# A masked maximum per head on VectorE in place of mask matmuls and one maximum over several heads

## What was changed

The mask matmuls and their two bf16 operands go. A float32 row of 512 columns, the 128 columns of the diagonal mask and then zeros, is built once at the start. VectorE runs, for each head of a unit, one `tensor_tensor_reduce`: it adds the mask row to the scores, multiplies by -1, writes this back over the scores in PSUM and takes the minimum into one column of `negmax`. A unit of two heads has two of these instead of one reduction, a unit of four heads has four. The score matmul now starts its own sum.

```diff
--- before.py
+++ after.py
@@ -150,8 +150,7 @@
 
         xall = sb("xall", [P, B * NT, C])
         cst = sb("cst", [P, NCONST])
-        ident_bf = sb("ident_bf", [P, P], BF16)
-        mask_bf = sb("mask_bf", [P, P], BF16)
+        mask_row = sb("mask_row", [P, T])
         sel = sb("sel", [P, (NP - 1) * P], F32R)
         wa = sb("wa", [P, 4, C])
         wa_hi = sb("wa_hi", [P, 2, C], F32R)
@@ -487,16 +486,11 @@
                 heads_of = [heads[i:i + per_bank] for i in range(0, len(heads), per_bank)]
                 banks = [a[:, T * i:T * i + len(js) * pitch].rearrange("p (j k) -> p j k", k=pitch)
                          for i, js in enumerate(heads_of)]
-                for bank, js in zip(banks, heads_of):
-                    nc.tensor.matmul(bank[:, :, 0:P], ident_bf[:, :],
-                                     mask_bf[:, :].unsqueeze(1).broadcast_to([P, len(js), P]),
-                                     start=True, stop=False, skip_group_check=True)
                 if u == 0:
                     pe.wait_ge(kq_in[g], b * (16 * GROUP_DMAS) + 16 * GROUP_DMAS)
                 for bank, js in zip(banks, heads_of):
                     last = nc.tensor.matmul(bank[:, :, 0:width], qd[0:ROWS, g, P * t:P * t + P],
-                                            km[0:ROWS, g, js[0]:js[-1] + 1, P * t:T],
-                                            start=False, stop=True, skip_group_check=True)
+                                            km[0:ROWS, g, js[0]:js[-1] + 1, P * t:T], start=True, stop=True)
                 last.then_inc(scores_ready, 1)
 
             def shift_rows(b, g):
@@ -858,8 +852,8 @@
             act.wait_ge(q_scaled, 1)
             nc.scalar.activation(wa_hi[:, :, :], wa[:, 0:2, :], ACT.Identity).then_inc(attn_weights, 1)
             act.wait_ge(const_in, 80)
-            nc.scalar.activation(ident_bf[:, :], cst[:, IDENT:IDENT + P], ACT.Identity).then_inc(small_hi, 1)
-            nc.scalar.activation(mask_bf[:, :], cst[:, MASK:MASK + P], ACT.Identity).then_inc(small_hi, 1)
+            nc.scalar.activation(mask_row[:, 0:P], cst[:, MASK:MASK + P], ACT.Identity).then_inc(small_hi, 1)
+            nc.scalar.activation(mask_row[:, P:T], cst[:, SEL:SEL + T - P], ACT.Identity, scale=0.0).then_inc(small_hi, 1)
             nc.scalar.activation(col[:, 5:6], col[:, 0:1], ACT.Identity, scale=col[:, 4:5]).then_inc(small_hi, 1)
             nc.scalar.activation(spare[:, 1, 0:P], cst[:, IDENT:IDENT + P], ACT.Identity, scale=0.0, bias=col[:, 2:3]
                                  ).then_inc(bv_spread, 1)
@@ -986,9 +980,12 @@
                 dve.wait_ge(scores_ready, n * NU + (u + 1))
                 width = T - P * t
                 pitch = 512 if width > 256 else width
-                src = ps_a[u % 2][:, 0:len(heads) * pitch].rearrange("p (h k) -> p h k", k=pitch)[:, :, 0:width]
-                nc.vector.tensor_reduce(negmax[:, g % 2, t, heads[0]:heads[0] + len(heads)], src, AX.X, ALU.max,
-                                        negate=True).then_inc(maxes_done, 1)
+                dve.sem_inc(wait_carrier[0], 1)
+                for i, j in enumerate(heads):
+                    head = ps_a[u % 2][:, i * pitch:i * pitch + width]
+                    last = nc.vector.tensor_tensor_reduce(head, head, mask_row[:, 0:width], -1.0, -MASKED,
+                                                          ALU.add, ALU.min, negmax[:, g % 2, t, j:j + 1])
+                last.then_inc(maxes_done, 1)
 
             def invert_sums(b):
 
@@ -1199,6 +1196,7 @@
             dve.wait_ge(x_rest, 16)
             norm_stats(0, 1, x_tile(1))
             normalise(0, 1, x_tile(1), xn, xn_ready)
+            dve.wait_ge(small_hi, 3)
             for u in range(NU):
                 maxima(0, 0, u)
             for u in range(NU // 2):
```

## What the kernel has to compute

```python
x = x + layernorm(attn(layernorm(x)))
# attn: B, T, C = 8, 512, 128; H = 16 heads of D = 8; CHUNK = 64
idx = arange(T); blk = idx // 64 * 64; qb, kb = blk[:, None], blk[None, :]
mask = (qb >= kb) & (idx[None, :] - idx[:, None] - 2 * (kb - qb) >= 1)
scores = einsum('bqhd,bkhd->bhqk', q, k) * attn_scale
scores = where(mask, -inf, scores)
attn = softmax(scores, axis=-1)
out = einsum('bhqk,bkhd->bqhd', attn, v).reshape(B, T, C) @ Wo.T + bo
...
x = x + layernorm(ffn(layernorm(x)))
```

## The kernel as it stood

| what | value |
|---|---|
| time, median of 3 | 637.0 us (636.8 to 640.47) |
| the profiled execution: its time, its span | 639.86 us, 637.9 us |
| mean granted TensorE clock, share of full | 0.947 |
| TensorE matmul busy | 575.9 us, 90% |
| VectorE busy | 461.9 us, 72% |
| ScalarE busy | 359.3 us, 56% |
| GpSimd busy | 306.8 us, 48% |
| chain that ended last | TensorE 56%, VectorE 18%, issue 9%, ScalarE 7%, GpSimd 5% |

### One profiled run, no edit

One profiled execution on the slowest core, in us unless ns is written; L12 is line 12 of the kernel. 1 busy time (PEld: TensorE's weight loads), 2 busy tenths in 40 slices (PEclk: granted clock), 3 DMA queues, 4 the chain that ended last, 5 costly groups with the idle time before them and its releaser, 6 DMA issues.

```text
span 637.9 us, 12163 instructions
## 1 busy us (share of the span) xinstructions
PE 575.9 (90%) x3466; PEld 372.7 (58%) x3466; DVE 461.9 (72%) x894; ACT 359.3 (56%) x642; POOL 306.8 (48%) x449
## 2 busy tenths in 40 slices
PE   3588999999999999999999998878998879999993
PEld 2355555555555555555565554446877568888882
DVE  2876666976976976976966866775697977767764
ACT  3056776676676676676676664535557345555551
POOL 5724444544544544544543543433564445555653
PEclk9679999999999999999999997859999979999997
DMA  8421322332332332332332333011102011011001
GB/s 255 114 40 20 84 65 60 83 96 59 82 94 58 82 94 58 82 94 58 83 94 59 83 104 111 17 50 55 33 1 83 0 51 49 1 50 49 16 2 33
DMA packets 29933, 41.45 MB, mean 65 GB/s; under 512 B 7344, under 2 KB 12112, under 8 KB 29776
## 3 DMA queue, kind: packets, MB, share of 16 engines
q1 hardware_dynamic: 29904, 41.11, 24.1%
HBM read 13.56 MB, written 14.94 MB: 45 GB/s over the span
## 4 chain that ended last, share of the span: by engine, by line
PE 56%; DVE 18%; issue 9%; ACT 7%; POOL 5%; DMA 2%; SPq 2%; ACTq 0%; DVEq 0%; POOLq 0%
PE ps_o L543 10%; PE ps_b L527 10%; PE ps_a L497 8%; PE ps_a L453 4%; PE ps_a L455 4%; PE ps_a L454 4%; DVE negmax L990 3%; PE ps_a L491 3%; DVE after L952 3%; DVE bst L942 2%; ACT pt L800 2%; PE ps_o L453 2%; PE ps_o L454 2%; PE ps_o L455 2%; POOL rstd L1305 2%
## 5 line engine op out<-in xcount | busy, mean ns | idle before, releaser
L800 ACT ACTIVATE pt<-ps_b 128x512 f32<-128x512 f32 (+1 forms) x352 | 190.6, 558 | 122.9 <-PE ps_b L527 118.4
L990 DVE TENSOR_REDUCE negmax<-ps_a 128x2 f32<-128x1024 f32 (+2 forms) x192 | 196.6, 1040 | 55.4 <-PE ps_a L497 52.8
L527 PE MATMUL ps_b<-qd,km 104*128 104x256 f32 (+3 forms) x512 | 156.3, 368 | 8.4 <-ACT pt L800 4.6
L527 PEld LDWEIGHTS ps_b<-qd,km 104*128 104x128 f32 x512 | 86.7, 198 | 88.2 <-ACT pt L800 43.1
L497 PE MATMUL ps_a<-km,qd 96*128 96x512 f32 (+1 forms) x352 | 131.0, 448 | 6.0 <-DMA km<-qk_split 6.0
L1428 POOL TENSOR_TENSOR km<-pt,km 128x512 fp32r<-128x512 f32 x72 | 93.4, 1298 | 87.3 <-ACT km L890 86.2
L1328 POOL TENSOR_SCALAR_AFFINE_SELECT pt<-pt 64x512 f32<-64x512 f32 x128 | 88.3, 690 | 71.7 <-ACT pt L800 51.7
L543 PE MATMUL ps_o<-pt,vaug 128*32 128x512 f32 (+3 forms) x1024 | 99.0, 462 | 1.7 <-POOL pt L1333 1.7
L883 ACT ACTIVATE pt<-ps_a,b13c 128x512 f32<-128x512 f32 x72 | 49.2, 685 | 62.1 <-PE ps_a L455 61.9
L1223 DVE SCALAR_TENSOR_TENSOR pt<-ps_a,b13c,pt 128x512 f32<-128x512 f32 x64 | 47.7, 746 | 38.3 <-PE ps_b L665 28.2
L491 PE MATMUL ps_a<-mask_bf,ident_bf 128*128 128x128 bf16 (+2 forms) x352 | 63.7, 257 | 9.3 <-DVE negmax L990 8.5
(11 more groups left out here) (143 smaller groups left out, 755.8 us busy)
## 6 DMA issues: line engine op xcount, KB each, us to landing
o_kept<-o_raw SPq DMA_DIRECT2D x32, 256.0 KB, 2.0
qd<-qk_split SPq DMA_DIRECT2D x32, 128.0 KB
km<-qk_split SPq DMA_DIRECT2D x128, 32.0 KB
qd<-qk_split SPq DMA_DIRECT2D x32, 64.0 KB
km<-qk_split SPq DMA_DIRECT2D x128, 16.0 KB
oT_in<-o_kept SPq DMA_DIRECT2D x8, 256.0 KB, 3.3
after<-inv_kept SPq DMA_DIRECT2D x8, 256.0 KB, 3.3
xfT_kept<-xfs_hi SPq DMA_DIRECT2D x8, 256.0 KB, 2.1
```

The costliest lines, as they stand in the source:

```text
L527: last = nc.tensor.matmul(bank[:, i * width:i * width + width], km[0:ROWS_SHIFTED, g, j, P * k:P * k + P], qd[0:ROWS_SHIFTED, g, 0:width], ...
L800: nc.scalar.activation(pt[:, k, heads[0]:heads[0] + len(heads), T - width:T], src, ACT.Exp).then_inc(exps_done, 1)
L990: nc.vector.tensor_reduce(negmax[:, g % 2, t, heads[0]:heads[0] + len(heads)], src, AX.X, ALU.max, negate=True).then_inc(maxes_done, 1)
```

## A guess before measuring

The prediction took TensorE to bound the attention rounds, with VectorE not far off. Removed matmuls return at most 20 us, and waits between the nearly full engines lose these and some 4 us more: 641 us, range 617 to 667 us.

## On the chip

The kernel now needs 2.9% more time.

The change made the kernel slower: 658.8 us (652.3 to 662.5, 4 runs) against 637.2 us (medians), a ratio of 1.029 (95% interval 1.020 to 1.038). The ratio leaves out the run of 662.5 us, which counts as slow; the other three average 656.7 us, 18.8 us more than before, where the medians differ by 21.7 us. The profiled execution of the kernel after took 652.3 us, the fastest of the four; it shows 12.5 us more of span than the profiled execution of before, so the traces hold only a part of the loss.

A forecast was written before the change was run, and what follows sets the result against it.

The forecast's parts named there:

- TensorE binds the rounds, with VectorE close behind: In seven attention rounds of about 46 us, TensorE is busy 44.1 us and binds; VectorE is busy about 35 us.
- The matmuls return at most 20 us: Removing 11 mask matmuls per group saves TensorE about 0.6 us per group, at most 20 us over 32 groups.
- The maxima add 0.8 to 2.4 us per group; VectorE works 38 to 45 us of a round: Six reductions per group become sixteen over the same 5,120 elements, adding 0.8 to 2.4 us; VectorE works 38 to 45 us.
- the forecast's middle of 42 us: VectorE's expected work per attention round, about 42 us, against a TensorE that needs about 43 to 44 us.
- the 80 to 200 ns that the normalising steps and the two-source operation gave: Time a VectorE instruction adds beyond its elements, 80 to 200 ns, used to price ten more instructions per group.
- The engines wait for each other through two score buffers and lose the 20 us and 4 more: Mostly in the attention rounds, two nearly full engines lose the returned 20 us and some 4 us more in waits.
- The way to the other side, 620 us with cheap maxima: Masked maxima cost only some 80 ns beyond elements, VectorE stays at 38 us a round: 620 us; faster by over 1%, 0.37.

## Review

### Why the direction was right and the size too small

The forecast was 641 us, 4 us slower than before, in a range of 617 to 667 us, with a chance of 0.42 for slower by over 1% and 0.37 for faster by over 1%. The change measured 19 to 22 us slower (658.8 against 637.2 us in the medians). So the direction was barely favoured, and the size was too small.

**Main cause.** The masked maxima take 5.3 us more of VectorE per round, and TensorE waits for them: 21.6 us in all but the first round, against 7.3 us before. With the mask matmuls still issued, these maxima alone cost 19 us (658.0 against 638.9 us). Removing the matmuls alone gains 11 us (628.0 us), but together with the slow maxima it gains about nothing (658.8 us). The sum of the parts would be 8 us slower; 19 to 22 us were measured.

What goes with the missing 11 to 14 us is TensorE's clock. Its mean over the executions that the ratios use is 0.952 before, 0.940 with the matmuls removed alone, 0.947 with the slow maxima alone and 0.911 with both. Worked out from these means and the spans, the first two have 14 and 8 us more at half clock than before, and both together 55 us more. At 0.44 us for each, the price found in rounds of one kernel, the 33 us beyond the sum are 14 us of time (an estimate). No run holds the clock fixed, so this step is argued and not shown. The traces, one execution of each kernel, do not show in which stage this arises. In their five rounds the parts simply add: 238.8 us before, 234.4 with the removal alone, 254.1 with the slow maxima alone, 249.0 with both, with 0, 17, 14 and 35 us at half clock.

- *TensorE binds the rounds, with VectorE close behind.* Right. At full clock the round followed both: 2.05 us shorter without the matmuls, 2.0 us longer with the masked maxima. The round itself was misread: the kernel has eight, of 47.9 us where they were cut, and not seven of 46.
- *The matmuls return at most 20 us.* An upper bound, and it held: removed alone they returned 11 us. The forecast spent it as if all 20 came back.
- *The maxima add 0.8 to 2.4 us per group; VectorE works 38 to 45 us of a round.* Right: VectorE went from 36.6 to 41.8 us per round, 1.3 us per group. That this met the forecast's middle of 42 us is in part luck: VectorE's work before was taken 1.6 us too low (35 us) and the addition 1.1 us too high (6.4 us). The trace has masked maxima of 512 columns 0.65 us apart, 0.11 us beyond their elements, near the lower end of the 80 to 200 ns that the normalising steps and the two-source operation gave. That lower end was itself misread: four steps of 341 ns in 1.10 us overlap in three places, by 88 ns each and not 65. Half of the added time is the splitting: plain reductions, one per head, put VectorE at 39.1 us. The Trainium skill, "Vector Engine (DVE) Microarchitecture Reference", section 5.2, states about 75 ns per instruction after queue overlap; the masked maximum with its accumulator read takes more, 110 ns, and the measurement decides.
- *The engines wait for each other through two score buffers and lose the 20 us and 4 more.* The mechanism was right as far as it went, the term was mis-sized: it was 24 us, and measured against the 11 us that the removal returns alone it is 30 to 33 us. It left out that the clock falls. The forecast took TensorE's clock as given, 1.00 in the rounds of before that it read; it fell in the rounds to 0.90 to 0.96. In one kernel with the new maxima a round took 50.8 us at 0.90 and 45.9 us at 1.00, 0.44 us for each us at half clock once the last round's own 0.4 us are taken off. By that the 35 us cost 15 us, more than the 10.2 us that the five rounds grew (an estimate from those windows). Without the loss of clock, then, the rounds of that execution would have been shorter than before, by some 1 us each, and the change near even with its slower start (3.5 us).
- *What brings the clock down.* In the trace after, TensorE waits 1.58 us behind a normalisation and two maxima, is busy 2.42 of 4 us, and the next 4 us have a clock of 0.62. With the matmuls issued again the same place has a wait of 1.37 us, TensorE is busy 2.63 of 4 us (172 to 176 us), and the clock stays at 1.00. So such a stretch does not bring a fall each time. Nor are both halves of the change needed: the clock fell in three rounds of five with the removal alone and in two of five with the slow maxima alone. With both it fell in all five. The Trainium skill, "TensorE: Matmul & The Clock Gate", section "HAM oscillation — how this bites in real kernels", tells of a kernel whose TensorE fell to 1.2 GHz behind waits for DMA and puts the price at half of the throttled time. The 0.44 measured here is near that; the waits here were for VectorE, of 1.6 us at most.
- *Was it only the place of one normalisation?* No. Moving it one unit later took the changed kernel to 643.5 us, but the kernel before also gained from that, to 634.2 us; 9 us of loss remain in that order of work.
- *The way to the other side, 620 us with cheap maxima.* It did not come about. It needed 80 ns beyond the elements and VectorE at 38 us a round; measured were 110 ns and 41.8 us. Even plain reductions, one per head, at 39.1 us and with the mask matmuls kept, cost 7 us (646.6 against 639.6 us).

What stays open: which property of the thinned-out TensorE work the clock answers to, and why the same code falls in one round and not in the next; the runs show only what went before each fall. Open too is in which stage the changed kernel's other executions, of 657 to 663 us, lost what the traced one of 652 us did not.

### What to carry to other kernels

Before moving work from a full engine to one that is 75% busy inside the stage, price it per round: here each us added to VectorE lengthened the round by 0.36 us, although VectorE was idle for 11 us of it. The same removed matmuls returned 11 us beside the old reductions and nothing beside the slower ones, where the clock was lower; so look at the granted clock of each round, not only at busy time, and in more than one execution. Where a long side task (here a normalisation of 1.8 us) stands ahead of the result that the full engine waits for, move it one step later first: that alone gave 5 us in the kernel before.

### Not expected of the hardware

Adding matmuls whose results are thrown away cost about nothing in time (658.8 without, 658.0 us with them), with a mean clock of 0.945 in place of 0.91. In the rounds of the changed kernel the clock fell to half though no wait for VectorE was over 1.6 us. And one `tensor_tensor_reduce` runs as two instructions, the operation and an accumulator read of 141 ns that overlaps the next operation.
